# Low-rank products one group later, and x loaded ahead of cond and fc_bias

**Profile.** One profiled execution on the slowest core, in us unless ns is written; L12 is line 12 of the kernel. 1 busy time (PEld: TensorE's weight loads), 2 busy tenths in 40 slices (PEclk: granted clock), 3 DMA queues, 4 the chain that ended last, 5 costly groups with the idle time before them and its releaser, 6 DMA issues.

```text
span 89.5 us, 1451 instructions
## 1 busy us (share of the span) xinstructions
PE 80.5 (90%) x473; PEld 69.9 (78%) x473; DVE 75.1 (84%) x95; ACT 67.3 (75%) x107; POOL 59.0 (66%) x62
## 2 busy tenths in 40 slices
PE   4899399699898999999999999999999999799930
PEld 3486288589786898898989898989898989489920
DVE  2538965837999999999999999999999999996940
ACT  6247798584998797988879879897979798828420
POOL 4637479384087888778795969595959595990000
PEclk9999999999999999999999999999999999999998
DMA  1899934996999798989897989898988970505174
GB/s 27 241 266 329 314 123 120 315 401 268 278 386 299 302 326 345 322 340 298 317 286 304 333 320 325 324 322 297 321 319 281 345 293 11 239 3 234 62 258 156
DMA packets 7560, 23.84 MB, mean 266 GB/s; under 512 B 950, under 2 KB 2240, under 8 KB 7552
## 3 DMA queue, kind: packets, MB, share of 16 engines
q1 hardware_dynamic: 7552, 23.74, 75.8%
HBM read 15.08 MB, written 8.39 MB: 262 GB/s over the span
## 4 chain that ended last, share of the span: by engine, by line
PE 61%; DMA 9%; SPq 8%; ACT 6%; POOL 5%; DVE 5%; issue 3%; ACTq 0%
PE py L477 35%; PE pz L468 12%; PE py L520 6%; PE py L515 6%; DMA cond_sb<-cond 5%; DMA raw<-packed 4%; POOL x_lo L256 3%; SPq L165 3%; POOL v_hl L246 3%; SPq L156 2%; ACT x_hi L310 2%; SPq L188 2%; ACT py L330 2%; DVE raw L379 1%; DVE cond_lo L420 1%
## 5 line engine op out<-in xcount | busy, mean ns | idle before, releaser
L256 POOL TENSOR_TENSOR x_lo<-raw,x_hi 128x512 fp32r<-128x512 f32 x14 | 18.1, 1290 | 15.5 <-ACT x_hi L310 14.0
L477 PE MATMUL py<-x_hi,w_hi 128*128 128x512 f32 (+1 forms) x68 | 26.0, 388 | 0.4 <-ACT w_hi L285 0.4
L477 PE MATMUL py<-x_lo,w_hi 128*128 128x512 f32 (+1 forms) x68 | 25.9, 386 | 0.0
L477 PE MATMUL py<-x_hi,w_lo 128*128 128x512 f32 (+1 forms) x68 | 25.6, 382 | 0.0
L374 DVE TENSOR_TENSOR x_lo<-raw,x_hi 128x512 fp32r<-128x512 f32 x18 | 21.2, 1182 | 1.7 <-ACT x_hi L299 1.5
L251 POOL TENSOR_TENSOR u_lo_bias<-raw,u_hi 64x512 fp32r<-64x512 f32 x16 | 20.5, 1284 | 0.9 <-ACT u_hi L317 0.9
L468 PE MATMUL pz<-x_hi,v_hl 128*128 128x256 f32 x64 | 16.3, 288 | 3.4 <-POOL v_hl L246 2.5
L379 DVE TENSOR_TENSOR raw<-py,raw 128x1024 f32<-128x1024 f32 x14 | 17.1, 1225 | 2.1 <-ACT py L330 1.6
L246 POOL TENSOR_TENSOR v_hl<-raw,v_hl 128x256 fp32r<-128x256 f32 x16 | 17.5, 1095 | 1.7 <-ACT v_hl L294 1.7
L468 PEld LDWEIGHTS pz<-x_hi,v_hl 128*128 128x128 f32 x64 | 12.1, 190 | 5.3 <-DVE x_lo L374 2.9
L468 PE MATMUL pz<-x_lo,v_hl 128*128 128x256 f32 x64 | 16.0, 283 | 0.0
(11 more groups left out here) (39 smaller groups left out, 78.7 us busy)
## 6 DMA issues: line engine op xcount, KB each, us to landing
raw<-packed SPq DMA_DIRECT2D x12, 896.0 KB, 7.1
outT<-raw SPq DMA_DIRECT2D x14, 512.0 KB, 4.2
raw<-packed SPq DMA_DIRECT2D x12, 256.0 KB, 4.2
raw<-packed SPq DMA_DIRECT2D x4, 128.0 KB, 4.3
outT<-raw SPq DMA_DIRECT2D x2, 256.0 KB, 2.9
outT<-raw SPq DMA_DIRECT2D x4, 128.0 KB, 2.1
w_raw<-wT SPq DMA_DIRECT2D x2, 128.0 KB, 3.4
u_lo_bias<-cond_hi SPq DMA_DIRECT2D x16, 8.0 KB
```

Source lines behind the costliest of these rows:

```text
L256: nc.gpsimd.tensor_tensor(x_lo[g % 2][:, 1, :], x_of(g)[:, N:2 * N], f32(x_hi[g % 2][:, 1, :]), ALU.subtract).then_inc(x_lo_ready[1], 1)
L477: return nc.tensor.matmul(y, w[:, c, o * P:(o + 1) * P], x[g % 2][:, c, cols], start=(c, n) == (0, 0), stop=False, skip_group_check=True)
```

**Old kernel.**

| what | value |
|---|---|
| time, median of 3 runs | 91.51 us (90.88 to 91.76) |
| profiled execution: its time, its span | 91.23 us, 89.5 us |
| TensorE busy | 80.5 us (90% of the span) |
| VectorE, ScalarE, GpSimd busy | 75.1, 67.3, 59.0 us |
| TensorE granted clock, mean | 0.997 |
| issue to landing, load of a whole group (896 KB) | 7.1 us |
| issue to landing, 256 KB piece of a group | 4.2 us |
| ScalarE, rounding of x of a group, one instruction | 1.05 us |
| second half of a finish (4 matmuls) on the chain that ended last | 0.48 us |

**Computes.**

```python
# x (128, 64, 256), u = v = fside (128, 1, 256, 16), b = cond (128, 1, 256), W (256, 256), fc_bias (256)
z1 = jnp.einsum('bfi,bir->bfr', x, v[:, 0]) / inch     # inch = 256
z = jnp.einsum('bfr,bor->bfo', z1, u[:, 0]) / r        # r = 16
y = jnp.einsum('bfi,oi->bfo', x, W) + fc_bias + z + b
return x + jax.nn.gelu(y, approximate=False)
```

**Patch.** In the stream of TensorE the `finish` of a group comes one group later, behind the next main products, and the main products of groups 0 to 2 go chunk by chunk. SyncE issues x and v of groups 1 and 2 ahead of cond and fc_bias, and LOOKAHEAD is 5. cond and fc_bias are added on VectorE, for all groups at once, and the sum is split in hi and lo; fc_bias has no rows of its own any more (74 contraction rows become 72). The streams of ScalarE, VectorE and GpSimd are put in another order to go with it. The diff, cut to these parts:

```diff
-COND_ROWS = 2 * QB
-BIAS_ROWS = COND_ROWS + 2
+BIAS_ROWS = 2 * QB
 EARLY = 4
 PIECES = {"x0": (0, N), "x1": (N, N), "v": (X_LEN, V_LEN), "u": (X_LEN + V_LEN, U_LEN)}
 WARM_UP = 13
-LOOKAHEAD = 4
+LOOKAHEAD = 5
...
-            def load_cond_rows(g):
-                for half, src in enumerate((f32(cond_hi[:, :]), cond_lo[:, :])):
+            def load_bias_rows(g):
+                for half in range(2):
                     at = QR + half * QB
                     sp.dma_start(f32(flat(u_lo_bias[g % 2][at:at + QB, :, :])),
-                                 src[QB * g:QB * (g + 1), :]).then_inc(bias_rows[g % 2], 16)
+                                 f32(bias_hl[QB * g:QB * (g + 1), half, :])).then_inc(bias_rows[g % 2], 16)
...
             load_piece(0, "v")
+            for g in (1, 2):
+                for piece in ("x0", "x1", "v"):
+                    load_piece(g, piece)
             sp.dma_start(cond_sb[:, :], cond).then_inc(cond_landed, 16)
-            sp.dma_start(fc_sb[:, :], fc_bias[None, :].to_broadcast([2, D])).then_inc(fc_landed, 16)
-            for piece in ("x0", "x1", "v"):
-                load_piece(1, piece)
+            sp.dma_start(fc_sb[:, :], fc_bias[None, :].to_broadcast([G * QB, D])).then_inc(fc_landed, 16)
             for g in range(2):
                 load_piece(g, "u")
-            for piece in ("x0", "x1", "v"):
-                load_piece(2, piece)
-            sp.wait_ge(fc_hl_ready, 1)
-            sp.wait_ge(cond_hi_ready, 1)
-            sp.wait_ge(cond_lo_ready, 1)
+            sp.wait_ge(bias_lo_ready, 1)
             for g in range(2):
-                sp.dma_start(f32(u_lo_bias[g][QR + COND_ROWS:QR + BIAS_ROWS, :, :]),
-                             f32(fc_hl[:, :]).unsqueeze(1).to_broadcast([2, NQ, D])).then_inc(fc_rows, 16)
-                load_cond_rows(g)
+                load_bias_rows(g)
             for piece in ("x0", "x1", "v"):
                 load_piece(3, piece)
             for g in (2, 3):
                 load_piece(g, "u")
+            for g in range(EARLY, LOOKAHEAD):
+                load(g)
 
             for g in range(G - 2):
                 if EARLY <= g + LOOKAHEAD < G:
                     load(g + LOOKAHEAD)
                 if g + 2 < G:
                     sp.wait_ge(y_done, g + 1)
-                    load_cond_rows(g + 2)
+                    load_bias_rows(g + 2)
                 store(g)
...
             split_v(0)
             split_v(1)
-            split_u(0)
-            split_u(1)
             split_x_last(2)
             split_v(2)
+            split_u(0)
             split_x_last(3)
             split_v(3)
+            split_u(1)
+            split_x_last(4)
+            split_v(4)
             split_u(2)
-            for g in range(3, G):
-                if g + 1 < G:
-                    split_x_last(g + 1)
-                    split_v(g + 1)
+            split_u(3)
+            for g in range(4, LAST):
+                split_x_last(g + 1)
+                split_v(g + 1)
                 split_u(g)
+            split_u(LAST)
...
-            act.wait_ge(fc_landed, 16)
-            act.wait_ge(fc_keep_ready, 1)
-            nc.scalar.mul(fc_part[:, :], fc_sb[:, :], fc_keep[:, 0:1]).then_inc(fc_part_ready, 1)
             split_x(1)
             split_v(1)
-            split_u(0)
-            round_z1(0)
-            split_u(1)
             split_x(2)
             split_v(2)
-            round_z1(1)
+            round_z1(0)
+            split_u(0)
             split_x(3)
             split_v(3)
+            round_z1(1)
+            split_u(1)
             gelu(0)
+            round_z1(2)
+            split_x(4)
+            split_v(4)
+            gelu(1)
             split_u(2)
-            round_z1(2)
-            gelu(1)
+            round_z1(3)
             split_u(3)
-            for g in range(3, G):
-                if g < LAST:
-                    split_x(g + 1)
-                    split_v(g + 1)
+            for g in range(4, LAST):
+                split_x(g + 1)
+                split_v(g + 1)
+                gelu(g - 2)
+                split_u(g)
                 round_z1(g)
-                gelu(g - 1)
-                if g < LAST:
-                    split_u(g + 1)
+            round_z1(LAST)
+            gelu(LAST - 2)
+            split_u(LAST)
+            gelu(LAST - 1)
...
-            dve.wait_ge(cond_landed, 16)
-            nc.vector.tensor_copy(cond_hi[:, :], cond_sb[:, :]).then_inc(cond_hi_ready, 1)
-            dve.wait_ge(cond_hi_ready, 1)
-            nc.vector.tensor_tensor(cond_lo[:, :], cond_sb[:, :], f32(cond_hi[:, :]),
-                                    ALU.subtract).then_inc(cond_lo_ready, 1)
-            dve.wait_ge(fc_part_ready, 1)
-            nc.vector.tensor_tensor(fc_hl[:, :], fc_sb[:, :], f32(fc_part[:, :]),
-                                    ALU.subtract).then_inc(fc_hl_ready, 1)
             for c in range(C):
                 split_x_chunk(1, c)
             dve.wait_ge(mask_ready, 1)
             mask_z1(0)
+            split_x_chunk(2, 0)
+            dve.wait_ge(cond_landed, 16)
+            dve.wait_ge(fc_landed, 16)
+            nc.vector.tensor_tensor(bias[:, :].rearrange("p (q d) -> p q d", q=NQ),
+                                    cond_sb[:, :].rearrange("p (q d) -> p q d", q=NQ),
+                                    fc_sb[:, :].unsqueeze(1).to_broadcast([G * QB, NQ, D]),
+                                    ALU.add).then_inc(bias_ready, 1)
+            dve.wait_ge(bias_ready, 1)
+            nc.vector.tensor_copy(bias_hl[:, 0, :], bias[:, :]).then_inc(bias_hi_ready, 1)
+            dve.wait_ge(bias_hi_ready, 1)
+            nc.vector.tensor_tensor(bias_hl[:, 1, :], bias[:, :], f32(bias_hl[:, 0, :]),
+                                    ALU.subtract).then_inc(bias_lo_ready, 1)
             split_z1(0)
             mask_z1(1)
+            split_x_chunk(3, 0)
             split_z1(1)
-            split_x_chunk(2, 0)
-            split_x_chunk(3, 0)
             add_residual(0)
             mask_z1(2)
+            split_x_chunk(4, 0)
             split_z1(2)
             add_residual(1)
-            for g in range(3, G - 1):
+            mask_z1(3)
+            split_z1(3)
+            for g in range(4, LAST):
+                split_x_chunk(g + 1, 0)
                 mask_z1(g)
-                split_x_chunk(g + 1, 0)
+                add_residual(g - 2)
                 split_z1(g)
-                add_residual(g - 1)
             mask_z1(LAST)
             split_z1(LAST)
-            add_chunks(G - 2)
+            add_residual(LAST - 2)
+            add_chunks(LAST - 1)
...
-            def main_first():
+            def main_chunked(g):
                 for c in range(C):
-                    if c == 0:
+                    if g == 0 and c == 0:
                         pe.wait_ge(first_x_hi, 1)
                     else:
-                        pe.wait_ge(x_hi_ready, x_hi_count(0, c))
-                    pe.wait_ge(w_hi_ready, c + 1)
+                        pe.wait_ge(x_hi_ready, x_hi_count(g, c))
+                    if g == 0:
+                        pe.wait_ge(w_hi_ready, c + 1)
                     for o in range(C):
-                        main_pass(0, o, c, 0, py[0][:, o, :])
-                    pe.wait_ge(x_lo_ready[c], 1)
+                        main_pass(g, o, c, 0, py[g][:, o, :])
+                    wait_x_lo(g, c)
                     for o in range(C):
-                        main_pass(0, o, c, 1, py[0][:, o, :])
-                    pe.wait_ge(w_lo_ready, c + 1)
+                        main_pass(g, o, c, 1, py[g][:, o, :])
+                    if g == 0:
+                        pe.wait_ge(w_lo_ready, c + 1)
                     for o in range(C):
-                        last = main_pass(0, o, c, 2, py[0][:, o, :])
+                        last = main_pass(g, o, c, 2, py[g][:, o, :])
                 last.then_inc(main_done, 1)
...
-            main_first()
+            main_chunked(0)
             ranks(0)
+            main_chunked(1)
             ranks(1)
-            main(1)
+            main_chunked(2)
             pe.wait_ge(sel_rows, 2)
-            pe.wait_ge(fc_rows, 16 * 2)
             finish(0)
             ranks(2)
-            main(2)
             finish(1)
             ranks(3)
+            main(3)
             finish(2)
-            for g in range(3, G - 2):
+            for g in range(4, LAST - 1):
+                ranks(g)
                 main(g)
-                ranks(g + 1)
-                finish(g)
-            wait_py(G - 2)
-            main_half(G - 2, 0)
+                finish(g - 1)
+            ranks(LAST - 1)
+            wait_py(LAST - 1)
+            main_half(LAST - 1, 0)
             ranks(LAST)
-            main_half(G - 2, 1).then_inc(main_done, 1)
-            finish(G - 2)
+            main_half(LAST - 1, 1).then_inc(main_done, 1)
+            finish(LAST - 2)
+            finish(LAST - 1)
```

(22 more changed lines are left out.)

**Forecast.** TensorE was taken to bound the kernel from 27.65 us on, so only that start moves: +2.8 us at most, less some 0.5 for a quicker landing, giving 93.8 us, slower by 2.5%, range 91.0 to 95.4.

**Outcome.** Slower: a run takes 16.0% more time than it did.

The changed kernel takes 106.06 us (106.00 to 106.19, 4 runs), the kernel before 91.58 us (90.88 to 91.76) beside it: a ratio of 1.160, with a 95% interval of 1.154 to 1.166. That is 14.5 us more, where 2.3 were forecast. Ratios here leave out executions that lie over 1.5% above the fastest of their kernel, so a median can lie a little off its ratio. The profiled execution took 106.1 us, with a span of 104.4 us where it was 89.5.

A forecast was written before the change was run, and what follows sets the result against it.

The forecast's parts named there:

- the place where the loss begins: Start of TensorE's stretch at rank products 4: 27.65 us before, forecast behind half of finish 2 ending at 30.5 us.
- The gate of the loads: SyncE's queue: split bias at 13.8 us, then four row copies, group 3 near 16.3 us, group 4 near 18.7.
- The wait for group 3 "hides in this": Start of the kernel: the wait near 19.5 to 22.2 us hides in the delay from group 4, adding nothing.
- the forecast path: Group 4 lands about 25.3 us, x is rounded, GpSimd works to 30.0, half of finish 2 ends at 30.5.
- its 30.5: End of half of finish 2, in us, where TensorE stood at 27.65 before.
- The change can only move the point at which that stretch begins: TensorE from 27.65 us on: bound by its own work, groups every 4.66 us, so only the stretch's start moves.
- The tail keeps its waits: End of the kernel: waits unchanged, since the same work lies between main products of group 13 and rank products 15.

**Why the prediction was wrong.**

It said slower, and it named the place where the loss begins, but it forecast 93.8 us for 106.06. The main cause of the measured time is that the loads of groups 3 and 4 stood in SyncE's queue behind a wait for the split bias, and that the streams of the engines carried this delay on to older work: rank products 4 began 7.1 us late (34.77 us against 27.65), and 5.0 of these went when the loads were issued ahead of the wait. The step that failed is that the wait for group 3 was put at nothing (it "hides"); the loop and the tail were put at nothing too.

1. **The gate of the loads: right in kind, too small.** The forecast was that SyncE, which waits for the split bias before it issues group 3, would issue it at about 16.3 us instead of 13.54 and group 4 at 18.7 instead of 15.91. They went out at 18.80 and 21.18. The bias was split at 16.1 us, not at 13.8: fc_bias, a row broadcast to 64 partitions behind six pieces of x and v, landed 6.1 us after it was issued, and the three operations on VectorE took 3.3 us to the end of the last. With the loads issued ahead of that wait, and nothing else changed, the kernel took 99.3 us instead of 106.1. This is the largest single cause: 6.8 of 14.5 us, though 1.5 of the 6.8 are the clock, which did not fall in the tail of that run, and need not belong to the loads.

2. **The wait for group 3 "hides in this": the step that failed.** The forecast followed the late load of group 4, landing at about 25.3 us, into finish 2 and rank products 4 alone, and let the shorter wait for group 3 vanish in it. But ScalarE's stream has x of group 3 ahead of z1 of group 1, so a wait of 7.83 us for a piece of x held up a product that was ready, and TensorE stood 4.02 us before finish 1. With group 1's work put ahead in the streams of ScalarE, GpSimd and VectorE, that wait was gone and rank products 3 began at 24.31 us instead of 27.79. The load of group 4 was not what the forecast path waited for: ScalarE came to its x at 29.29 us with no wait for data, held up by the chain from group 3 over finish 1, the first GELU and residual, and the mask of group 2. From there to rank products 4 it took 5.5 us, where the forecast had 5.2 from the landing to its 30.5: that part was right. The clock was no term of the sum at all: at 0.51 of full speed, finish 1 and rank products 3 took 3.7 us and not 1.9.

3. **"The change can only move the point at which that stretch begins": wrong.** The forecast took TensorE's 4.66 us as the period of both kernels. The new order of VectorE, the rest of the next x ahead of the mask, closed a ring through ScalarE and GpSimd with a period of 4.87 us. From rank products 4 to 14 the loss was 3.2 us. Swapping the two operations back brought the period to 4.66 us and took 1.8 of the 3.2 away, with a ratio of 1.129 instead of 1.160; part of that fall is a sooner start and a clock that stayed up in the tail. The other 1.4 us stay, mostly right behind rank products 4, where VectorE's rest of x of group 5 took 2.88 us against 1.18 in the mean of the kernel before; no run took this away. The kernel before had given a hint: VectorE was busy 75.1 us of 89.5 there, and its loop had no idle time either.

4. **"The tail keeps its waits": wrong.** The forecast compared the work between main products 13 and rank products 15, which is indeed the same, and not what comes after it. A z1 buffer is free when the finish of two groups before has read it, so with finish 13 behind rank products 15 ScalarE waited 4.01 us to round z1 of group 15, and u of group 15 came later too. From rank products 14 to the last matmul the tail grew from 11.2 to 16.2 us. With finish 13 ahead of rank products 15 the kernel took 105.14 us: the wait then passed to VectorE's mask, and the last u, which stands behind that z1 on ScalarE, was late all the same (TensorE waited 0.87 us for it). From rank products 14 to the last matmul it took 14.3 us at the full clock, and the changed order, in the run with cond and fc_bias issued first, took 14.7 at the full clock too: so this order costs little by itself, some 0.4 us of the tail. The fall of the clock to 0.54 costs about 1.5: half of main products 14 and finish 13 took 3.9 us from 90.52 to 94.40, against 2.3 for the same number of the same instructions before (79.49 to 81.83).

5. **What stays open.** With all three at once (the loads ahead of the wait, finish 13 ahead of rank products 15, the mask ahead of the rest of x) the ratio is 1.040 (1.030 to 1.049). The trace, of an execution of 96.65 us, puts 1.8 us of the rest ahead of rank products 4, 1.3 from there to 14, and about 2.6 behind. At the start TensorE waited 1.98 us for the split z1 of group 0, which VectorE makes directly behind the split of the bias, and 0.85 us for the bias rows; so the bias on VectorE has a part in it. At the end the last u came late, by its place in ScalarE's stream: finish 13 had freed its buffer 6.2 us before. How much of the rest is the price of deferring the low-rank products was not shown: no run took the deferral away, and none moved the bias or the last u.

The ring of point 3 has its last link in the trace: GpSimd's rest of x ends at 49.19 us, and VectorE's rest of x, which takes 0.69 us where it starts ahead of GpSimd's (at 30.36 us), starts at 48.20 and ends at 49.74, 0.55 us behind GpSimd. The Trainium skill, "SBUF — State Buffer", section "SBUF: two separate sides", says that a VectorE operation with two inputs in SBUF and a GpSimd operation that reads SBUF take a shared pair of ports as an exclusive lock, the one that comes second being fully blocked. The trace agrees: 1.54 us for VectorE where it came second, 0.69 where it came first, and then GpSimd's operation took 1.80 us and not 1.29. The split of the bias was stretched in the same way: its last operation ends at 16.09 us, 0.55 us behind a GpSimd operation that ends at 15.54, and took 1.67 us.

**What to carry to other kernels.**

In an engine's stream a wait for a transfer holds up everything behind it, whatever it belongs to, so older work goes ahead of newer loads, and a queue that issues loads should not wait for computed data while later loads need nothing. When a stage is deferred by one step, recheck in both ends and in the loop which buffer it now frees late, and follow one period around all engines: an order that leaves each engine's list of operations alone can still close a ring that is longer than the bottleneck's own work. Put a price on the clock as well where a forecast has TensorE stand idle for microseconds, and where one run differs from another in a dip of the clock, take that dip out before the rest is put down to the edit.

**What the runs showed of the hardware.**

- TensorE's busy share hid the loss in the loop: from 42 to 83 us the row of the changed kernel says 41.00 us busy of 41.00, at a period of 4.87 us and not 4.66. The starts of equal instructions showed it, the shares did not.
- Equal waits did not give equal clocks. The kernel before has a wait of 1.49 us at 9.8 us with no fall; the changed kernel has waits of 1.07 and 0.56 us ahead of 18.9 us and runs at 0.51 from there to 29.2. In the tail its wait of 2.14 us is followed by 0.54; with cond and fc_bias issued first, a wait of 2.15 us at the same place is followed by no fall (1.00 from 81 to 98 us).
- A difference of 0.3 us in starting points doubled an operation: the rest of x on VectorE took 1.54 us when it started 0.3 us behind GpSimd's (48.20 and 47.90), and 0.69 us when it started 0.05 us ahead of it (30.36 and 30.41); then it was GpSimd's that grew, from 1.29 to 1.80 us.
